# Mamba input stage: one summed xs, a split of C's rows alone, and backward groups that open their sums with the forward output

**Trace summary.** How to read it: one execution, slowest core, us unless ns; L and a number is a source line. 1 busy time by engine, 2 the same in 40 slices (tenths; PEclk the granted TensorE clock), 3 DMA queues, 4 the chain that set the end, 5 groups by cost and what they waited for, 6 DMA issues and landing times. The chain is left out here.

```text
span 2244.2 us, 31022 instructions; the slowest of 8 cores (2226.1 to 2244.2 us)
## 1 busy us (share of the span) xinstructions
PE 1827.3 (81%) x11734; PEld 1006.9 (45%) x11734; DVE 1726.9 (77%) x1304; ACT 1169.4 (52%) x2011; POOL 1286.0 (57%) x631
## 2 busy tenths in 40 slices
PE   7897537878888788878888886867598999899998
PEld 3332124544444454545444442234233333378886
DVE  1798438999999999999999995459455777245676
ACT  3566345665747566664856651400124666645554
POOL 0232219999999999999999993015000211235553
PEclk9898759999999999999999998979899999999999
DMA  2367994452826344372725414595700000000000
GB/s 62 91 214 238 255 193 118 98 177 55 216 59 154 114 123 155 79 211 77 211 74 119 173 48 137 153 205 90 68 1 1 2 2 2 1 1 4 8 8 11
DMA packets 124754, 224.87 MB, mean 100 GB/s; under 512 B 55464, under 2 KB 62240, under 8 KB 124288
## 3 DMA queue, kind: packets, MB, share of 16 engines
q1 hardware_dynamic: 124608, 222.90, 38.6%
HBM read 151.86 MB, written 71.00 MB: 99 GB/s over the span
## 5 line engine op out<-in xcount | busy, mean ns | idle before, releaser
L743 POOL TENSOR_TENSOR b_hid<-b_hid,b_c_row 128x1024 f32<-128x1024 f32 x240 | 564.7, 2358 | 60.3 <-ACT b_carry L796 38.6
L889 PE MATMUL b_p_op<-b_diag_b,b_dtx_t 128*128 128x128 f32 x3072 | 399.6, 284 | 158.7 <-DVE b_hid L850 151.5
L889 PEld LDWEIGHTS b_p_op<-b_diag_b,b_dtx_t 128*128 128x128 f32 x3072 | 364.7, 195 | 323.5 <-DVE b_hid L850 178.2
L733 POOL TENSOR_TENSOR b_inp<-ahead_room,b_b_row 128x1024 f32<-128x1024 f32 x192 | 453.0, 2359 | 9.1 <-DMA b_b_row<-row_scratch 9.1
L937 PE MATMUL b_p_y<-b_hid,kept_ident 64*64 64x512 f32 x3072 | 374.8, 598 | 7.9 <-POOL b_hid L743 7.0
L850 DVE TENSOR_TENSOR_SCAN b_hid<-b_decay,b_carry,b_p_op 128x1024 f32<-128x1024 f32 x144 | 336.3, 2335 | 9.1 <-PE b_p_op L889 7.6
L850 DVE TENSOR_TENSOR_SCAN b_hid<-b_p_op,b_carry,b_inp 128x1024 f32<-128x1024 f32 x144 | 336.5, 2337 | 0.0
L796 ACT ACTIVATE b_carry<-b_hid 128x1 f32<-128x1 f32 x384 | 76.9, 200 | 344.2 <-DVE b_hid L850 341.0
L1708 DVE TENSOR_REDUCE g_part_max<-g_p_x 128x1 f32<-128x1024 f32 x128 | 153.7, 1217 | 87.4 <-PE g_p_x L1819 87.4
L792 ACT ACTIVATE b_decay<-ahead_room,ahead_a_neg 128x1024 f32<-128x1024 f32 x192 | 218.1, 1136 | 0.0
L792 ACT ACTIVATE b_p_op<-ahead_room,ahead_a_neg 128x1024 f32<-128x1024 f32 x192 | 211.9, 1104 | 0.1
(11 more groups left out here) (227 smaller groups left out, 2646.0 us busy)
## 6 DMA issues: line engine op xcount, KB each, us to landing
b_c_row<-row_scratch SPq DMA_DIRECT2D x80, 512.0 KB, 16.8
b_b_row<-row_scratch SPq DMA_DIRECT2D x64, 512.0 KB, 17.0
xs_scratch<-a_xs SPq DMA_DIRECT2D x16, 768.0 KB, 6.9
dt_scratch<-a_dt SPq DMA_DIRECT2D x16, 768.0 KB, 7.5
dtx_scratch<-a_dtx SPq DMA_DIRECT2D x16, 768.0 KB, 6.8
ahead_room<-dt_scratch SPq DMA_DIRECT2D x24, 512.0 KB, 5.7
ahead_room<-dtx_scratch SPq DMA_DIRECT2D x24, 512.0 KB, 4.8
ahead_room<-xs_scratch SPq DMA_DIRECT2D x24, 512.0 KB
```

What stands on the lines that cost most here:

```text
L733: pool.tensor_tensor(inp[:, turn % NI, :], dtx[:, g % 2, :], b_row[:, i, :], ALU.mult).then_inc(s["input_pool"], 1)
L743: pool.tensor_tensor(h, h, c_row[:, i, :], ALU.mult).then_inc(s["product_pool"], 1)
L889: mm = pe.matmul(p_op[:, u % NS, block_of(b)], dtx_t[:, g % 2, block_of(b)], diag_b[:, k, block_of(b)], start=True, stop=True)
```

**Timings so far.**

| | us |
|---|---|
| three runs: median (lowest to highest) | 2244.78 (2243.94 to 2245.97) |
| the profiled execution: its own time | 2245.96 |
| its span on the slowest core (all cores 2226.1 to 2244.2) | 2244.2 |
| busy in the span: PE / VectorE / ScalarE / GpSimd | 1827.3 / 1726.9 / 1169.4 / 1286.0 |

**Task.**

```python
x_in = concatenate([x_norm, x_norm[:, ::-1]], axis=0)      # both directions
xz = x_in @ W_in; xr, z = split(xz, 2)
xr = silu(causal_conv4(xr) + conv_b)                       # "xs" below
dbl = xr @ W_xproj                                         # 12 dt columns, 16 of B, 16 of C
dt = softplus(dbl[..., :12] @ W_dt + b_dt)
h = exp(dt * A) * h + (dt * xr) * B_t                      # the scan, per state
y_t = einsum('ben,bn->be', h, C_t)
y = (y + xr * D) * silu(z)                                 # skip term xr * D
out = (fwd(y @ W_out) + rev(y @ W_out)[:, ::-1]) * 0.5 + x_flat
```

**Modification.**

- xs of the backward direction, reversed, is added to that of the forward direction in place (one VectorE addition of 128x1536 per tile, after the tile's dt*xs), and only this sum is stored, after dt*xs. The scratch has no direction any more.
- B and C rows are stored as soon as they are there. Only C's rows are split, on 128 partitions of 128 columns instead of 512 columns: the rows are loaded back from DRAM into that form, split by GpSimd, and the parts stored. The last two tiles are split inside the scan, after its ninth state, in a tile that the output uses later.
- In the scan a forward group opens its sum with D times the summed xs; a backward group has no such product and opens with the forward output, which is loaded one group ahead.

```diff
@@ mamba_inputs, SyncE, step T
+                    reach(sp, s["dbl"], c, 1, 1)
+                    for d in range(2):
+                        k, h = place(c, d)
+                        sp.dma_start(row_d[d, k, :, h * TT:(h + 1) * TT],
+                                     dbl[DR * d:DR * d + 32, c % 2, :]).then_inc(s[f"st_row{c % 2}"], 16)
                     reach(sp, s["dt"], c, EB, EB)
                     store_pair(c, dt_d, dt[:, c % 2], s[f"st_dt{c % 2}"])
...
-                    (6 stores of part, 2 of the rows; then, for c = T - 5:)
-                    store_pair(c, xs_d, xs[:, c % XD], s[f"st_xs{c % XD}"])
+                    reach(sp, s["xsum"], c, 1, 1)
+                    sp.dma_start(xs_d[c // 2, :, :, c % 2 * TT:(c % 2 + 1) * TT], xs[:, c % XD, 0, :, :]
+                                 ).then_inc(s[f"st_xs{c % XD}"], 16)
+                c = T - 7
+                if active(c) and c < LATE_SPLIT:
+                    load_rows_to_split(sp, c, row_d, c_rows[:, c % 2, :], s[f"rows{c % 2}"])
+                c = T - 8
+                if active(c) and c < LATE_SPLIT:
+                    store_parts(sp, c, bc_d, part[:, c % 2], s[f"st_bc{c % 2}"])
@@ GpSimd: split_rows, five operations on 128x128 instead of 128x512
+    pool.tensor_scalar(hi, rows, 1.0, 0.0, ALU.mult, ALU.add).then_inc(step, 1)
+    pool.tensor_tensor(r1, rows, hi, ALU.subtract).then_inc(step, 1)
+    pool.tensor_scalar(mid, r1, 1.0, 0.0, ALU.mult, ALU.add).then_inc(step, 1)
+    pool.tensor_tensor(r2, r1, mid, ALU.subtract).then_inc(step, 1)
+    pool.tensor_scalar(lo, r2, 1.0, 0.0, ALU.mult, ALU.add).then_inc(step, 1)
@@ VectorE, after the tile's dt*xs
+                    reach(dve, s["dtx"], c, EB, EB)
+                    to = xs[:, c % XD, 0, :, :]
+                    dve.tensor_tensor(to, to, xs[:, c % XD, 1, :, ::-1], ALU.add).then_inc(s["xsum"], 1)
@@ selective_scan, GpSimd, in the loop over units
+                if u == LATE_SPLIT_AT:
+                    pool.wait_ge(s["late_rows"], 2 * 32)
+                    for c in range(NT - LATE_SPLIT):
+                        split_rows(pool, c, late_rows[:, c, :], late_rest, late_parts[:, c], s["late_step"], s["pool_go"])
@@ TensorE
             def fold(g):
                 pe.wait_ge(s["yf"], (g - GROUPS // 2 + 1) * 16)
+                pe.wait_ge(s["y_out"], g)
...
-                                   xs[half(i), CK - (m + 1) * TT:CK - m * TT][:, ::-1], start=False, stop=False)
+                                   xs[half(i), CK - (m + 1) * TT:CK - m * TT][:, ::-1], start=True, stop=False)
...
-                if u % NST == 0:
+                if u % NST == 0 and second(u // NST):
+                    fold(u // NST)
+                elif u % NST == 0:
                     skip(u // NST)
-                if u % NST == FOLD_AT and second(u // NST):
-                    fold(u // NST)
```

More of the change, by code:

```diff
@@ L66 @@
 XS_DEPTH = 4
+HALF = 64
+SEG = 128
+PARTS_EACH = 2 * 3 * 16
+LATE_SPLIT = NT - 2
 INPUT_STORES = [f"st_xs{i}" for i in range(XS_DEPTH)] + ["st_bc0", "st_bc1", "st_row0", "st_row1", "st_gate", "st_dt0",
@@ L73, in inputs_but_steps, with place, load_rows_to_split, store_parts @@
     for i in range(XS_DEPTH):
-        engine.wait_ge(stored_by[f"st_xs{i}"], (n + XS_DEPTH - 1 - i) // XS_DEPTH * 32)
+        engine.wait_ge(stored_by[f"st_xs{i}"], (n + XS_DEPTH - 1 - i) // XS_DEPTH * 16)
     for i in range(2):
-        engine.wait_ge(stored_by[f"st_bc{i}"], n // 2 * 96)
+        engine.wait_ge(stored_by[f"st_bc{i}"], min(n, LATE_SPLIT) // 2 * PARTS_EACH)
         engine.wait_ge(stored_by[f"st_row{i}"], n // 2 * 32)
     engine.wait_ge(stored_by["st_gate"], n * 16)
+def place(c, d):
+    jj = c if d == 0 else NT - 1 - c
+    return jj // 2, jj % 2
+def load_rows_to_split(sp, c, row_d, tile, loaded):
+    for d in range(2):
+        k, h = place(c, d)
+        src = row_d[d, k, NST:2 * NST, h * TT:(h + 1) * TT].rearrange("r (s t) -> r s t", t=SEG)
+        sp.dma_start(tile[HALF * d:HALF * (d + 1), :], src).then_inc(loaded, 16)
+def store_parts(sp, c, bc_d, parts, stored_by):
+    for d in range(2):
+        k, h = place(c, d)
+        for i in range(3):
+            dst = bc_d[d, k, NST * i:NST * (i + 1), h * TT:(h + 1) * TT].rearrange("r (s t) -> r s t", t=SEG)
+            sp.dma_start(dst, parts[HALF * d:HALF * (d + 1), i, :]).then_inc(stored_by, 16)
+def split_rows(pool, c, rows, rest, parts, step, go):
+    hi, mid, lo = (parts[:, k, :] for k in range(3))
+    r1, r2 = rest[:, 0, :], rest[:, 1, :]
+    pool.sem_inc(go, 1)
+    pool.tensor_scalar(hi, rows, 1.0, 0.0, ALU.mult, ALU.add).then_inc(step, 1)
+    reach(pool, step, c, 5, 1)
+    pool.tensor_tensor(r1, rows, hi, ALU.subtract).then_inc(step, 1)
+    reach(pool, step, c, 5, 2)
+    pool.sem_inc(go, 1)
+    pool.tensor_scalar(mid, r1, 1.0, 0.0, ALU.mult, ALU.add).then_inc(step, 1)
+    reach(pool, step, c, 5, 3)
+    pool.tensor_tensor(r2, r1, mid, ALU.subtract).then_inc(step, 1)
+    reach(pool, step, c, 5, 4)
+    pool.sem_inc(go, 1)
+    pool.tensor_scalar(lo, r2, 1.0, 0.0, ALU.mult, ALU.add).then_inc(step, 1)
 def inputs_of_tiles(engine, stored_by, n):
@@ L125, in mamba_inputs @@
         dbl = sb("dbl", [128, 2, TT])
-        part = sb("part", [128, 2, 3, TT], BF16)
-        rest = sb("rest", [128, 2, TT])
+        c_rows = sb("c_rows", [128, 2, SEG])
+        part = sb("part", [128, 2, 3, SEG], BF16)
+        rest = sb("rest", [128, 2, SEG])
         dt = sb("dt", [128, 2, 2, EB, TT])
@@ L138, in mamba_inputs @@
             "squared", "var", "lnv", "rstd", "normed", "proj", "xr", "gate", "halo", "conv_step", "conv",
-            "xs", "xproj", "dbl", "part_step", "parts", "dtproj", "dt", "dtx", "sp_go", "pool_go")}
+            "xs", "xproj", "dbl", "rows0", "rows1", "part_step", "dtproj", "dt", "dtx", "xsum", "sp_go", "pool_go")}
         own = list(s.values())
@@ L187, in step @@
                 if active(c):
+                    reach(sp, s["dbl"], c, 1, 1)
+                    sp.sem_inc(s["sp_go"], 1)
+                    for d in range(2):
+                        k, h = place(c, d)
+                        sp.dma_start(row_d[d, k, :, h * TT:(h + 1) * TT],
+                                     dbl[DR * d:DR * d + 32, c % 2, :]).then_inc(s[f"st_row{c % 2}"], 16)
                     reach(sp, s["dt"], c, EB, EB)
@@ L195, in step @@
                 if active(c):
-                    reach(sp, s["parts"], c, 1, 1)
+                    reach(sp, s["xsum"], c, 1, 1)
                     sp.sem_inc(s["sp_go"], 1)
[L198 to L208, removed]
-                    sp.sem_inc(s["sp_go"], 1)
-                    store_pair(c, xs_d, xs[:, c % XD], s[f"st_xs{c % XD}"])
+                    sp.dma_start(xs_d[c // 2, :, :, c % 2 * TT:(c % 2 + 1) * TT], xs[:, c % XD, 0, :, :]
+                                 ).then_inc(s[f"st_xs{c % XD}"], 16)
+                c = T - 7
+                if active(c) and c < LATE_SPLIT:
+                    reach(sp, s[f"st_row{c % 2}"], c // 2, 32, 32)
+                    reach(sp, s["part_step"], c - 1, 5, 0)
+                    sp.sem_inc(s["sp_go"], 1)
+                    load_rows_to_split(sp, c, row_d, c_rows[:, c % 2, :], s[f"rows{c % 2}"])
+                c = T - 8
+                if active(c) and c < LATE_SPLIT:
+                    reach(sp, s["part_step"], c, 5, 5)
+                    sp.sem_inc(s["sp_go"], 1)
+                    store_parts(sp, c, bc_d, part[:, c % 2], s[f"st_bc{c % 2}"])
                 c = T - 2
@@ L265, in split_bc @@
             def split_bc(c):
[L267 to L284, removed]
+                reach(pool, s[f"rows{c % 2}"], c // 2, 32, 32)
+                stored(pool, s[f"st_bc{c % 2}"], c, 2, PARTS_EACH)
+                split_rows(pool, c, c_rows[:, c % 2, :], rest, part[:, c % 2], s["part_step"], s["pool_go"])
             def step(T):
@@ L289, in step @@
                     edges(c)
-                c = T - 5
-                if active(c):
+                c = T - 7
+                if active(c) and c < LATE_SPLIT:
                     split_bc(c)
-            for T in range(NT + 5):
+            for T in range(NT + 6):
                 step(T)
@@ L379, in tap @@
                         reach(dve, s["halo"], c, 2, 2)
-                        stored(dve, s[f"st_xs{c % XD}"], c, XD, 32)
+                        stored(dve, s[f"st_xs{c % XD}"], c, XD, 16)
                         reach(dve, s["xproj"], c - XD, 1, 1)
                         reach(dve, s["dtx"], c - XD, EB, EB)
+                        reach(dve, s["xsum"], c - XD, 1, 1)
                     dve.tensor_scalar(out, src, wt, None, ALU.mult).then_inc(s["conv_step"], 1)
@@ L394, in step @@
                         reach(dve, s["dtproj"], c, EB, 0)
-                        reach(dve, s["part_step"], c - 1, 4, 2)
                         stored(dve, s[f"st_row{c % 2}"], c, 2, 32)
@@ L509 @@
 POOL_STATES = tuple(n for n in range(NST) if n not in VECTOR_STATES)
-HALF = 64
```

(47 more changed lines are left out.)

**Predicted.** VectorE was taken to bound the first stage, the DMA queue its end, VectorE and GpSimd the scan. Terms: -5 - 6 - 1.5 + 2.5 = -10 us, so 2235 us, 8 times in 10 between 2221 and 2245 us.

**Effect.** The kernel now needs 0.52% less time.

| | before | after |
|---|---|---|
| median of 20 runs each, us | 2244.28 | 2233.97 |
| ratio after / before, 95% interval | | 0.9948 [0.9928, 0.9967] |
| profiled execution: its own time / span of its slowest core, us | 2245.96 / 2244.2 | 2239.2 / 2237.4 |
| mean of the spans of its eight cores, us | 2236.1 | 2222.7 |

A forecast was written before the change was run, and what follows sets the result against it.

The forecast's parts named there:

- First stage: VectorE sets the pace, about 25 us a tile; relieved of the split, less the addition, net -5 us over six tiles.
- remainder: First stage: of the 2.5 us a tile that the split holds VectorE up, about 0.7 should stay with a quarter of the columns.
- The addition: First stage, VectorE: 128x1536, about 1.75 us a tile, partly swallowed by a 2.54 us wait for TensorE's projection.
- End of the first stage: The DMA queue is the limit; about 1.5 MB less stored, though later, at some 260 GB/s gives -6 us.
- Scan, late split: Ten small operations, some 3.5 us, on a GpSimd without slack in the scan: charged +2.5 us.
- Scan, backward groups: Scan, VectorE and GpSimd nearly fully busy: TensorE's missing products buy only -1.5 us, from rarer waits for inputs.
- The strongest way to the other side: Slow taps not the split's doing: addition costs 14 us, GpSimd's delay 3.5, against 7 saved in the queue: 2255 us.

The follow-up runs named there:

- the single run of 2249.01 us: The changed kernel with the ten GpSimd operations of the late split on 8 of the 128 columns: 2249.01 us in one run.

**Why the total was right and its terms were not.**

The kernel went from 2244.28 to 2233.97 us where 2235 us were forecast. **The main cause of the gain is that GpSimd's split no longer holds VectorE up in the first stage.** With nothing changed in the kernel before but the width of those five operations (128 columns instead of 512) it took 2227.72 us where the kernel before, run beside it, took 2247.98, ratio 0.9921 [0.9900, 0.9943]; with the wide split put back into the changed kernel it took 2251.97 us, slower than before (1.0030 [1.0003, 1.0057]). In the changed kernel the split is both narrower and later; the width alone is enough. Term by term, times of stretches as means over the eight cores:

- **First stage, forecast -5 us; measured -12.4 us. This is the term that was mis-sized.** The mechanism was right: behind each tile's copy of the projection four convolution taps took 5.25 us instead of 2.73 while GpSimd worked, and take 2.73 now; the normalisation behind them went from 1.62 to 1.21 us. The forecast had 1.8 us a tile (2.5 less a remainder of 0.7) in six tiles, some 11 us. VectorE's work in taps and normalisation fell by 17.1 us: there was no remainder, and the normalisation had been left out. With the addition left out the stretch took 140.9 us instead of 158.8, so 17.9 us came off besides it.
- **The addition** takes 1.80 us where 1.75 were forecast, and was forecast to be partly hidden in VectorE's wait for the projection. It was: of its 12.4 us in the stretch 5.5 show (140.9 to 146.4), and the wait is 3.6 us with it and 8.2 without. The same wait also holds something that the forecast did not see, the hold-up come round once more. The normalised tile feeds TensorE's input projection, that feeds ScalarE, and that the next tile's projection: narrowing the split alone took this wait from 13.9 to 8.8 us, and in three tiles of the changed kernel TensorE's wait for the normalised tile fell from 7.5 to 0.5 us. That this chain closes is read from the waits, not tested alone.
- **End of the first stage, forecast -6 us for fewer stored bytes; measured -1.2 us.** The saving in bytes is there: with the second direction's xs stored again, the stretch from the last copy to the scan stage grew by 6.7 us (36.0 to 42.7). But 42.7 us is 5.5 more than before needed for as much xs. The forecast said "though later" and gave that no price. The sum of both directions can only go out behind dt*xs, and the parts of C behind it, so the last tile's xs, which had landed 18 us ahead of the scan stage, now lands 1.5 us ahead of it (slowest core). How the 5.5 us divide stays open: the place of the stores was not changed alone, the rows of C are now loaded back as well, and a kernel that only reached its last copy 19.1 us earlier, by the narrowed split, needed 1.4 us more behind it.
- **Scan, late split, forecast +2.5 us; measured +4.6 us** in the forward groups (536.9 to 541.5), 3.9 of them in the first group, where the late split stands. GpSimd, without slack there, is away for 4.5 us, and VectorE has a wait of 5.2 us behind it that was not there before. With one sixteenth of the columns GpSimd was still away for 3.0 us, and waited longer for its rows, and the forward groups took 540.9 us. That points at the chain of small operations and the load of the rows, and not at their size, but the two were not separated, and no kernel ran without the late split.
- **Scan, backward groups, forecast -1.5 us; measured -6.0 us** (517.4 to 511.4), and not from fewer TensorE products: put back, they cost 0.4 us. The rest comes with the forward output's early place and load, which were not tried apart.
- **The strongest way to the other side** had the slow taps from another cause and the addition at full price, 2255 us. The narrowed split rules out the first. The changed kernel with the wide split back took 2251.97 us, but beside a kernel before at 2247.98: by the ratio, some 7 us more than before and not the 10 of that forecast, as the addition is half hidden there too.

The errors (-7.4, +4.8, +2.1 and -4.5 us) leave about -5 on a forecast of -10: two of them cancel most of the other two, and that is luck. With +0.8 us ahead of the first copy and of the first scan and +0.9 behind the last scan that makes about the 13.4 us that the kernel gained on the mean of its cores in the two profiled executions. The two medians above differ by 10.3 us, and the ratio of 0.9948 stands for 11.7 us. A total this near its forecast is no proof of its terms.

The Trainium skill, page "SBUF — State Buffer", section "Who interferes with whom", says that a VectorE instruction with two SBUF inputs contends with a GpSimd instruction that reads SBUF, and calls their shared pair of ports an exclusive lock. The traces agree that the two contend: taps (source and running sum, both in SBUF) took 5.25 us for four beside GpSimd's operations of 128x512, 3.14 us beside those of 128x128 and 2.73 us alone. GpSimd paid as well: its five operations of 128x512 took 5.3 us beside the taps and 4.2 us where VectorE waited. The two did not simply take turns by whole instructions, as 6.9 us of undisturbed work (2.73 and 4.2) ran in 5.9 us; on this the measurement decides.

**What to carry to other kernels.**

Where one engine's rows are slower in one place than in another for the same shape, look at what GpSimd runs at that moment; narrowing its work can be worth more than the bytes or products that a change is about, here 19 us of the first stage for a slice in three lines. A wait in a loop over tiles can be two things at once: here 5 of its 13.9 us were the slowed work of the tile before coming round, and another 5 were slack that hid half of an addition. Price the place of a store in the queue as well as its bytes: here 6.7 us of bytes were saved, and 5.5 us were lost in the same stretch, probably because the last stores came later. And cut the stretches where the code changes: a stretch that ran over the forward and three backward groups showed +3.1 us, which is +4.6 and -1.5.

**What the runs showed of the hardware.**

**The hold-up works both ways.** In after the split's operations start in the middle of the taps, when their rows have come back from DRAM, and then it is GpSimd that does not get through. In its timeline the same operation of 128x128 takes 11.24 us in one tile and 0.30 us at the end of the stage, where VectorE idles:

```profile
196.12 11.24 POOL L113 TENSOR_SCALAR a_part<-a_c_rows 128x128 bf16<-128x128 f32 x1 [7.18 <-DMA a_c_rows<-row_scratch]
...
258.10 0.30 POOL L113 TENSOR_SCALAR a_part<-a_c_rows 128x128 bf16<-128x128 f32 x1 [13.97 <-DMA a_c_rows<-row_scratch]
```

It ends at 207.36, when VectorE has done its taps and its products of dt and xs and steps to the addition at 207.23. The Trainium skill, page "SBUF — State Buffer", the same section, says that issue order decides who blocks; the traces agree with it. In the kernel before with its split narrowed, operations of the same 128x128 began ahead of the taps (122.19 against 122.31 us), the first took 0.36 us, and VectorE lost 0.4 us; in after they began behind the first taps, and GpSimd lost some 11 us. It was not let in after one instruction of VectorE, but after its row of taps and products, issued one behind the other, was over. The copies of the tile's edges stand behind that operation in GpSimd's order, and so VectorE waited 2.0 and 1.9 us for them in two tiles of after.

**The changed kernel's time spreads more, and pairs of cores go together.** Most of its runs lie between 2225 and 2246 us, most of those of before, taken beside them, between 2240 and 2246. In the profiled execution cores 4 and 5, which work on the same image, took 303.7 and 304.6 us from the last scan to the third layer, the other six 287.7 to 291.0. The waits of VectorE in the window layer, core 4 (first) and core 2 (second):

```profile
DVE e_fold L1424 <- DMA flat<-attended_scratch: 40.5, 1, 40.5
```

```profile
DVE e_fold L1424 <- DMA flat<-attended_scratch: 30.9, 1, 30.9
```

Cores 4 and 5 started their last scans 1.7 us apart (1346.2 and 1347.9 us from their own starts), the pairs of before 4.8 to 9.2 us apart. Over the eight traces of this study, 8 pairs less than 2.5 us apart took 299.3 us on the mean for that stretch (291.2 to 315.6), 16 pairs more than 5 us apart 291.8 (289.3 to 296.5); three of the 8 lie within the range of the 16. The extreme is 314.8 and 316.3 us for two cores 0.1 us apart, in the single run of 2249.01 us. So two cores that reach this layer's transfers together (on core 4 of after 37584 of its 40972 packets between 1400 and 1640 us are under 512 bytes) may slow each other, and a kernel that brings its cores into step can lose part of its gain there. Nothing was run to test that, and it stays an association.
